# Shared tiles' down products two chunks behind, VectorE's order laid anew, five adding transfers ahead of the roots, in an attention and expert layer

## Chip, cores and metric

One core of one Trainium2 chip. The metric is the device time of one execution in microseconds (us), lower is better.

## The reference

Four sequences of 1024 tokens with D = 256 pass one transformer layer with a norm behind each half:

```python
x = layernorm(x + attention(x))      # 16 heads of 128, causal
x = layernorm(x + ffn(x))
# ffn(x): shared = silu(x @ Ws_gate) * (x @ Ws_up) @ Ws_down          (256 -> 352 -> 256)
#         routed = the top 2 of 8 experts of the same form (256 -> 176 -> 256),
#                  each weighted by its softmax score
```

The layer norm subtracts the mean and divides by sqrt(variance + 1e-5). All is in float32; the kernel splits every operand of a matmul into a high and a low half (float32r) and sums three products, low x high, high x high and high x low.

## The kernel before

Everything is ordered by hand, queue by queue, with semaphores. Each engine works through its own list in order, so an instruction that waits holds all that stand behind it in its list.

**Attention** runs over pairs of heads with a planned order of steps (`TENSOR_ORDER`, `attention_schedule`). A step has a place, and ScalarE and VectorE take their parts of it at that place plus a lag (`SCALAR_LAG`, `VECTOR_LAG`, `engine_order`). What the last pair leaves over runs as `TAIL` (L517 to 520): the turns (transposes) and products of probabilities and values ("pv") of the last unit, and the four outputs ("o", output 0 to 3: the product with w_o, 12 matmuls each, of which the last two need the last unit's head). Turn 0 waits until GpSimd has divided the probabilities by their sums (L1132). VectorE adds every output to the residual stream (L1030) and takes its statistics (`stats`, L316). Then the program block ends, and all engines enter the feed-forward block together.

**Feed-forward** works on tiles of 512 tokens (T0 to T7). Tiles 0 to 3 of the shared expert ("early shared tiles") come first, then the routed rows, then tiles 4 to 7 with the last norm ("last stage").

- A shared tile has three chunks of hidden columns (128, 128, 96). `chunk` on TensorE (L1514) makes gate and up, 6 matmuls each, and then the down product of an earlier chunk (`project_down`, L1497, 12 matmuls). ScalarE makes silu of the gate (`gate_out`, L1636), VectorE multiplies with up (`hidden_out`, L1789), ScalarE takes the high half (`hidden_high`, L1642), VectorE the low half (`hidden_low`, L1795). The gate of chunk k waits for the silu of k-1, its up for the hidden of k-1. The three down products of a tile gather in `yP`; VectorE adds them to the stream (`add_shared`, L1806), and the next tile's first down product waits for that.
- `front` (L1457) transposes a tile's tokens on TensorE; `high` (ScalarE, L1630) and `low` (VectorE, L1751) split them. F6 and F7 are the fronts of the router for the last two tiles, whose attention norm ScalarE makes here (L337), four blocks for each. `logits`, `shift_scores`, 15 `pick_part`s, `rank` and 6 `place_part`s give each token's two slots (L468, "slot numbers").
- GpSimd sends the rows to their slots by 16 indirect transfers (L485); when all have landed, SyncE loads blocks of 128 rows (L1441) under a table that VectorE makes (`tabulate`). 71 blocks pass a pipeline of turn, gate and up, turn, down, scaling, and an indirect store by GpSimd (L1988). Weights of the experts are split on ScalarE (`act_high`) and VectorE (`weight_low`), between the chunks of the early tiles; piece 5 is the last, and the rows wait for it.
- In the last stage SyncE loads for each tile the rows of the first choice (L1448), GpSimd adds those of the second by an adding transfer (`add_second`, L1993), VectorE adds both to the stream (`add_rows`, L1820) and takes mean and variance (`final_moments`, L1908 to 1916). GpSimd makes the reciprocal root and the offset (`rstd_of`, L2001 and L2003; "root" of a unit), ScalarE norms four blocks (`final_norm`, L1717), SyncE stores them (L1451). Units 0 to 6 are tiles 0 to 6; tile 7 is units 7 and 8. Two result buffers alternate, so the norm of a unit waits for the store of the one two tiles before.

The lists of the last stage in ScalarE's queue, which the change does not touch, are L1721 to 1742:

```python
chunk(5, 1); high("T", 6); chunk(5, 2); final_norm(0); chunk(6, 0); final_norm(1)
chunk(6, 1); high("T", 7); final_norm(2); chunk(6, 2); final_norm(3)
chunk(7, 0); final_norm(4); chunk(7, 1); chunk(7, 2)
```

Of the kernel before, what the change touches and what calls it, by code (L numbers as in the profile page):

```python
# [27 lines left out]
ALU = mybir.AluOpType  # L28
# [460 lines left out]
def layer(nc, query, w_q, b_q, w_k, b_k, w_v, b_v, w_o, b_o, w_router, we_gate, we_up, we_down,  # L489
# [27 lines left out]
    TAIL = outs[:1] + left[:3] + outs[1:2] + left[3:] + outs[2:]  # L517
    assert [s["kind"] for s in left[:4]] == ["turn"] * 3 + ["pv"]
    TAIL = [dict(s, place=k) for k, s in enumerate(TAIL)]
    TAIL += [dict(kind="stats", k=s["j"], place=s["place"] + 2.25) for s in TAIL if s["kind"] == "o"]  # L520
# [740 lines left out]
def feed_forward(nc, rt, raw_shared, shared_gu, xT_rest, w_in, weights, out):  # L1261
# [30 lines left out]
    with ExitStack() as st:  # L1292
# [58 lines left out]
        def tokens(t):  # L1351
# [16 lines left out]
        fin_spread, fin_pow, fin_rstd, result_done = (  # L1368
            sem(n) for n in ("fin_spread", "fin_pow", "fin_rstd", "result_done"))
# [53 lines left out]
        with nc.Block() as block:  # L1423
            @block.sync
            def _(sp):
# [23 lines left out]
                for u, (j, lo, hi) in enumerate(UNITS):  # L1449
                    sp.wait_ge(result_done, u + 1)  # L1450
                    sp.dma_start(flat[:, j * TT + lo:j * TT + hi, :], result[j % 2][:, lo:hi, :]).then_inc(stored[j % 2], 16)  # L1451
# [4 lines left out]
            def _(pe):  # L1456
# [57 lines left out]
                def chunk(t, c):  # L1514

                    n, k = front_no["T", t], SC * t + c
                    if c == 0:
                        if t == 0:
                            pe.wait_ge(rt.shared_in_low, 2)
                        pe.wait_ge(tok_low, DC * n + DC)  # L1520
                    if k == SC * EARLY:
                        pe.wait_ge(r_hid, MOST)
                    elif k:
                        pe.wait_ge(silu_done, k)
                    hidden(gateP, gate_up_parts[0], c, half_of["T", t]).then_inc(gate_full, 1)
# [56 lines left out]
                project_down(0, SC - 1)  # L1582
# [20 lines left out]
                for i in range(MOST + 2):  # L1603
                    if i < MOST:
# [12 lines left out]
                for t in range(EARLY, TILES):  # L1617
                    for c in range(SC):
                        chunk(t, c)
                        if c == 1 and t + 1 < TILES:  # L1620
                            front("T", t + 1)
                project_down(TILES - 1, SC - 1)

            @block.scalar
            def _(act):
# [64 lines left out]
                for i in range(MOST + 2):  # L1690
# [12 lines left out]
                    if i == MOST - 1:  # L1703
                        high("T", EARLY)
# [3 lines left out]
                def final_norm(u):  # L1708
# [7 lines left out]
                    for b in range(lo, hi):  # L1716
# [28 lines left out]
            def _(dve):  # L1745
# [75 lines left out]

                rt.add_moments(dve, LAST)
# [9 lines left out]
                add_shared(0)  # L1832
# [7 lines left out]
                hidden_low(1, 0)  # L1840
                for part in range(3, 9):
# [14 lines left out]
                weight_low(dve, 6)  # L1856
                hidden_low(2, 0)
                add_shared(1)
                hidden_out(2, 1)
                tabulate(0)  # L1860
                hidden_low(2, 1)
                low("T", 3)
                hidden_out(2, 2)
                weight_low(dve, 2)
                hidden_low(2, 2)
                hidden_out(3, 0)
                weight_low(dve, 4)
                hidden_low(3, 0)
                add_shared(2)
                tabulate(1)  # L1870
                hidden_out(3, 1)
                hidden_low(3, 1)
                weight_low(dve, 5)
                chunk(3, 2)
# [11 lines left out]
                for i in range(MOST + 1):  # L1886
# [9 lines left out]
                    if i == MOST - 1:  # L1896
# [20 lines left out]

                chunk(4, 0)
# [3 lines left out]
                hidden_out(5, 0)  # L1922
                add_rows(0)
                hidden_low(5, 0)
                add_shared(4)
                final_moments(0)
                hidden_out(5, 1)
                add_rows(1)
                hidden_low(5, 1)
                low("T", 6)  # L1930
                hidden_out(5, 2)
                final_moments(1)
                hidden_low(5, 2)
                add_rows(2)
                hidden_out(6, 0)
                final_moments(2)
                hidden_low(6, 0)
                add_shared(5)
                hidden_out(6, 1)
                add_rows(3)  # L1940
                hidden_low(6, 1)
                low("T", 7)
                final_moments(3)
                hidden_out(6, 2)
                add_rows(4)
                hidden_low(6, 2)
                final_moments(4)
                hidden_out(7, 0)
                add_rows(5)
                hidden_low(7, 0)  # L1950
                add_shared(6)
                hidden_out(7, 1)
                final_moments(5)
                hidden_low(7, 1)
                add_rows(6)
                hidden_out(7, 2)
                add_rows(7)
                hidden_low(7, 2)
# [4 lines left out]
                final_moments(8)  # L1963

            @block.gpsimd
            def _(pool):
# [76 lines left out]
```

## Time and profile before

| what | value |
|---|---|
| runs (3), median | 2181.55 us |
| lowest and highest | 2178.74 and 2186.47 us |
| the profiled execution, own time | 2184.04 us |
| its span, first to last instruction | 2182.3 us |
| busy: TensorE, VectorE, ScalarE, GpSimd | 98%, 74%, 59%, 38% |
| mean granted TensorE clock | 0.992 |

PE is TensorE, DVE VectorE, ACT ScalarE, POOL GpSimd, SP SyncE; a q behind the name is its instruction queue. "L1030" is line 1030 of the kernel. In a timeline row the first number is the start in us from the span's start, the second the duration, "x2" the number of instructions merged, and the bracket the idle time of the engine before it with what ended it. The profile gives the clock as a share: 1.00 is 2.4 GHz, 0.50 is 1.2 GHz.

### The profile page before, as it was taken

What the parts mean: (1) busy time and instruction counts of PE and PEld (TensorE: products, weight loads), DVE (VectorE), ACT (ScalarE), POOL (GpSimd) and SP (SyncE); (2) the same over time, 40 slices, a digit from 0 to 9 for tenths busy, and PEclk for the clock granted to TensorE, in tenths of its full rate; (3) what the DMA queues carried; (4) which work ended last, traced back from release to release, by engine and by line L of the source; (5) the groups of instructions that cost most, each with busy time, mean ns of one, the idle gap of its engine ahead of it and who ended that gap; (6) DMA issues with size and microseconds to landing.
All of it is one profiled execution on the core that took longest, in us unless ns stands there. A gap on an engine that the chain in (4) does not pass through costs nothing. (4 is left out here: it accounts for less than half of the span.)

```text
span 2182.3 us, 46827 instructions
## 1 busy us (share of the span) xinstructions
PE 2133.1 (98%) x13518; PEld 1916.3 (88%) x13518; DVE 1617.4 (74%) x4665; ACT 1276.9 (59%) x2779; POOL 827.0 (38%) x1023
## 2 busy tenths in 40 slices
PE   8999999999999999999999999999999999889997
PEld 6899998988898889898888898898888998779986
DVE  5777777787777777777778777777777777576657
ACT  4655655565655555656655555656555565556655
POOL 5333333343333543243233633433234532234443
PEclk9999999999999999999999999999999999999999
DMA  3100100100000020100000201000001100233447
GB/s 115 49 20 19 34 20 20 39 21 21 21 16 21 23 73 18 36 21 21 16 21 16 80 25 39 16 21 21 16 16 38 41 10 6 57 108 118 130 141 171
DMA packets 100039, 93.41 MB, mean 43 GB/s; under 512 B 7680, under 2 KB 95376, under 8 KB 99696
## 3 DMA queue, kind: packets, MB, share of 16 engines
q1 hardware_dynamic: 89120, 68.87, 10.9%
q0 software_dynamic: 10704, 21.96, 3.5%
q8 instruction: 100, 1.64, 0.3%
q14 instruction: 115, 0.94, 0.1%
HBM read 66.73 MB, written 25.12 MB: 42 GB/s over the span
## 5 line engine op out<-in xcount | busy, mean ns | idle before, releaser
L1132 POOL TENSOR_SCALAR probs<-probs,inverse 128x128 f32<-128x128 f32 (+7 forms) x512 | 383.2, 751 | 769.7 <-DVE inverse L1050 769.1
L959 ACT ACTIVATE probs<-banks,shift 128x128 f32<-128x128 f32 (+7 forms) x512 | 379.6, 742 | 248.8 <-DVE shift L1044 244.9
L965 ACT ACTIVATE probsT_high<-turnP 128x512 fp32r<-128x512 f32 (+2 forms) x640 | 323.2, 532 | 182.9 <-PE turnP L886 177.1
L1054 DVE TENSOR_TENSOR probsT_low<-turnP,probsT_high 128x512 fp32r<-128x512 f32 (+2 forms) x640 | 375.1, 603 | 22.9 <-ACT probsT_high L965 20.1
L886 PE MATMUL turnP<-ident,probs 128*128 128x128 f32 x2304 | 339.6, 272 | 1.3 <-issue 1.3
L1041 DVE TENSOR_REDUCE row_max<-banks 128x1 f32<-128x128 f32 (+6 forms) x448 | 307.2, 686 | 0.2
L886 PEld LDWEIGHTS turnP<-ident,probs 128*128 128x128 f32 x2304 | 275.8, 140 | 31.7 <-issue 1.7
L803 PE MATMUL unitP<-probsT_high,v_low 128*128 128x512 f32 (+2 forms) x640 | 253.6, 396 | 2.5 <-DVE probsT_low L1054 1.6
L876 PE MATMUL banks<-kT_high,qT_high 128*128 128x512 f32 (+2 forms) x768 | 235.6, 361 | 7.9 <-issue 3.5
L803 PE MATMUL unitP<-probsT_high,v_high 128*128 128x512 f32 (+2 forms) x640 | 230.2, 360 | 0.0
L803 PE MATMUL unitP<-probsT_low,v_high 128*128 128x512 f32 (+2 forms) x640 | 230.1, 360 | 0.0
L876 PE MATMUL banks<-kT_high,qT_low 128*128 128x512 f32 (+2 forms) x768 | 221.4, 342 | 0.0
L876 PE MATMUL banks<-kT_low,qT_high 128*128 128x512 f32 (+2 forms) x768 | 220.9, 342 | 0.0
L803 PE MATMUL banks<-xT_high,wqk_low 128*128 128x512 f32 x512 | 209.0, 408 | 1.4 <-DVE xT_low L1014 0.9
L1038 DVE CUSTOM_DVE_ANT_0 banks<-banks,maskneg 128x128 f32<-128x128 f32 x512 | 150.9, 295 | 76.4 <-PE banks L876 66.9
L803 PE MATMUL banks<-xT_low,wqk_high 128*128 128x512 f32 x512 | 201.9, 394 | 0.0
L803 PE MATMUL banks<-xT_high,wqk_high 128*128 128x512 f32 x512 | 201.7, 394 | 0.0
L1020 DVE SCALAR_TENSOR_TENSOR qT_low<-banks,bias_cols,qT_high 128x512 fp32r<-128x512 f32 x128 | 96.1, 751 | 108.9 <-ACT qT_high L945 108.3
L945 ACT ACTIVATE qT_high<-banks,bias_cols 128x512 fp32r<-128x512 f32 x128 | 88.2, 689 | 119.7 <-PE banks L803 118.4
L803 PE MATMUL banks<-wo_high,headT_low 128*128 128x256 f32 x512 | 151.9, 297 | 4.6 <-DVE headT_low L1059 3.5
L1020 DVE SCALAR_TENSOR_TENSOR kT_low<-banks,bias_cols,kT_high 128x512 fp32r<-128x512 f32 x128 | 96.1, 751 | 78.9 <-ACT kT_high L945 78.9
L876 PEld LDWEIGHTS banks<-kT_low,qT_high 128*128 128x128 f32 x768 | 135.3, 188 | 18.9
(293 smaller groups left out, 5201.3 us busy)
## 6 DMA issues: line engine op xcount, KB each, us to landing
x_stage<-x_disp SPq DMA_DIRECT2D x71, 129.0 KB
raw_wqk<-in_L_attn_w_q SPq DMA_DIRECT2D x64, 128.0 KB, 2.2
raw_wqk<-in_L_attn_w_k SPq DMA_DIRECT2D x64, 128.0 KB, 2.3
raw_wv<-in_L_attn_w_v SPq DMA_DIRECT2D x32, 256.0 KB, 2.7
raw_wo<-in_L_attn_w_o SPq DMA_DIRECT2D x32, 256.0 KB, 2.7
x_stage<-in_L_attn_query SPq DMA_DIRECT2D x8, 512.0 KB, 4.3
stream<-in_L_attn_query SPq DMA_DIRECT2D x4, 1024.0 KB, 6.8
w_routed<-y_rows SPq DMA_DIRECT2D x8, 512.0 KB, 9.5
```

The costliest lines, as they stand in the source:

```text
L803: made = pe.matmul(dst, a[x][ra], b[y][rb], start=first and j == 0, stop=last and j == 2)
L876: made = pe.matmul(slot[:, at0 + lo:at0 + hi], qT[h][x][:, qi * P:(qi + 1) * P], kT[h][y][:, lo:hi], start=j == 0, stop=j == 2)
L886: made = pe.transpose(turned_block(s)[0][:, (i - first) * P:(i - first + 1) * P], probs[g][:, i, kb * P:(kb + 1) * P], ident[:])
L945: act.activation(dst[:, s["part"] * BANK:(s["part"] + 1) * BANK], slot, ACT.Identity, bias=bias_cols[:, "qk".index(kind), head_at(n, s["he ...
L959: act.activation(probs[quad][:, i, 0:keys], slot[:, at0:at0 + keys], ACT.Exp, bias=shift[:, row:row + 1], scale=SCALE, accum_out=row_sum[: ...
L965: act.activation(high, source, ACT.Copy).then_inc(turn_high, 1)
L1020: dve.scalar_tensor_tensor(low[:, r], slot, bias_cols[:, "qk".index(kind), head_at(n, s["head"])], high[:, r].bitcast(F32), ALU.add, ALU.s ...
L1038: made = dve.tensor_tensor_reduce(diagonal, diagonal, maskneg[:], 1.0, -3e38, ALU.add, ALU.max, row_max[:, 0, row:row + 1])
L1041: made = dve.reduce_max(row_max[:, 1, row:row + 1], slot[:, at0:at0 + qi * P], AX.X)
L1054: dve.tensor_tensor(low, source, high.bitcast(F32), ALU.subtract).then_inc(turn_low_done, 1)
L1132: pool.tensor_scalar(r, r, inverse[:, row:row + 1], 1.0, ALU.mult, ALU.mult).then_inc(divided, 1)
```

## The change

On TensorE the down product of chunk k is done behind gate and up of chunk k+2, where it was k+1. In `TAIL` three turns go ahead of output 0 and the products ahead of output 1, and the last statistics move into the next block. VectorE's hand-written order changes in the early tiles and in the last stage. The split of T4 comes one row later on ScalarE and VectorE. The rows wait for the weight pieces 4 and 5 at row 0 and row 2, where they waited for piece 5 ahead of row 0. GpSimd issues five adding transfers ahead of the root of unit 0. VectorE norms the very last block beside ScalarE (`norm_here`), and the last store waits for both.

```diff
-    TAIL = outs[:1] + left[:3] + outs[1:2] + left[3:] + outs[2:]
+    TAIL = left[:3] + outs[:1] + left[3:] + outs[1:]
     assert [s["kind"] for s in left[:4]] == ["turn"] * 3 + ["pv"]
     TAIL = [dict(s, place=k) for k, s in enumerate(TAIL)]
-    TAIL += [dict(kind="stats", k=s["j"], place=s["place"] + 2.25) for s in TAIL if s["kind"] == "o"]
+    TAIL += [dict(kind="stats", k=s["j"], place=s["place"] + 2.25) for s in TAIL if s["kind"] == "o" and s["j"] < 3]
...
                 for u, (j, lo, hi) in enumerate(UNITS):
                     sp.wait_ge(result_done, u + 1)
+                    if u == len(UNITS) - 1:
+                        sp.wait_ge(normed_here, 1)
...
                     hidden(upP, gate_up_parts[1], c, half_of["T", t]).then_inc(up_full, 1)
-                    if k and k != SC and k != SC * EARLY:
-                        project_down((k - 1) // SC, (k - 1) % SC)
+                    if k - SC * EARLY * (t >= EARLY) >= 2:
+                        project_down((k - 2) // SC, (k - 2) % SC)
...
                 front("F", 7)
-                project_down(0, SC - 1)
                 front("T", 1)
...
+                project_down(EARLY - 1, SC - 2)
                 project_down(EARLY - 1, SC - 1)
                 pe.wait_ge(tabled, 2)
-                pe.wait_ge(*lows_after(CONVERTED[-1]))
...
                 for i in range(MOST + 2):
+                    if i == 0:
+                        pe.wait_ge(*lows_after(4))
+                    if i == 2:
+                        pe.wait_ge(*lows_after(5))
...
+                project_down(TILES - 1, SC - 2)
                 project_down(TILES - 1, SC - 1)
```

ScalarE, in the loop over the rows and in `final_norm`:

```diff
                         act.activation(r_hT(i - 1, 0), hTP[(i - 1) % 2], ACT.Copy).then_inc(h_high, 1)
+                    if i == MOST:
+                        high("T", EARLY)
...
-                    if i == MOST - 1:
-                        high("T", EARLY)
...
-                    for b in range(lo, hi):
+                    for b in range(lo, hi - 1 if u == len(UNITS) - 1 else hi):
```

VectorE, with `low("T", EARLY)` from i == MOST - 1 to MOST as on ScalarE, `rt.add_stats(dve, LAST, 3)` ahead of `rt.add_moments`, and the new function:

```diff
+                def norm_here(u):
+                    j, lo, hi = UNITS[u]
+                    dve.wait_ge(fin_rstd, u + 1)
+                    dve.wait_ge(stored[j % 2], 16 * (j // 2))
+                    dve.tensor_scalar(result[j % 2][:, hi - 1, :], stream[:, j * TT + hi - 1, 0:D], rstd[j % 2][:, hi - 1:hi],
+                                      offset[j % 2][:, hi - 1:hi], ALU.mult, ALU.add).then_inc(normed_here, 1)
```

VectorE's two orders in the early tiles, then in the last stage. In the first part `add_shared(0)` moves from behind `low("T", 1)` to behind `hidden_low(1, 0)`, ahead of pick parts 3 to 8; what follows `place_part` becomes, calls of one line in order from left to right:

```python
hidden_out(2, 0); hidden_low(2, 0); tabulate(0); hidden_out(2, 1); add_shared(1); hidden_low(2, 1)
low("T", 3); hidden_out(2, 2); hidden_low(2, 2); weight_low(6); hidden_out(3, 0); hidden_low(3, 0)
weight_low(2); hidden_out(3, 1); add_shared(2); hidden_low(3, 1); tabulate(1); weight_low(4)
chunk(3, 2); weight_low(5); add_shared(3)
```

The last stage after the change (`chunk` is `hidden_out` and `hidden_low`):

```python
chunk(4, 0); chunk(4, 1); low("T", 5); chunk(4, 2); chunk(5, 0); add_rows(0)
hidden_out(5, 1); add_shared(4); hidden_low(5, 1); low("T", 6); final_moments(0)
hidden_out(5, 2); add_rows(1); hidden_low(5, 2); final_moments(1)
hidden_out(6, 0); add_rows(2); hidden_low(6, 0); hidden_out(6, 1); add_shared(5); hidden_low(6, 1)
low("T", 7); final_moments(2); hidden_out(6, 2); add_rows(3); hidden_low(6, 2); final_moments(3)
hidden_out(7, 0); add_rows(4); hidden_low(7, 0); final_moments(4)
hidden_out(7, 1); add_shared(6); hidden_low(7, 1); add_rows(5)
hidden_out(7, 2); add_rows(6); hidden_low(7, 2); final_moments(5); add_rows(7); final_moments(6)
add_last(0); final_moments(7); add_last(1); final_moments(8); norm_here(8)
```

GpSimd's order of adding transfers and roots:

```diff
-                add_second(0)
-                add_second(1)
-                add_second(2)
+                for j in range(5):
+                    add_second(j)
                 rstd_of(0)
-                add_second(3)
+                add_second(5)
                 rstd_of(1)
-                add_second(4)
-                add_second(5)
-                rstd_of(2)
                 add_second(6)
                 add_second(7)
+                rstd_of(2)
```

## Rows read from the trace of the kernel before

**Rows 1.** Windows by stage: stretch, length, each engine's busy us (instructions), clock, DMA share, GB/s

```profile
1888.90:1958.00 69.10, 63.93 (x369) 54.70 (x370) 46.15 (x100) 41.31 (x60) 24.21 (x27) 0.95 0.43 121
1958.00:2111.60 153.60, 150.96 (x1076) 144.74 (x1075) 92.83 (x360) 97.89 (x285) 67.13 (x70) 0.98 0.39 119
...
2130.20:2177.30 47.10, 38.13 (x217) 30.91 (x216) 42.68 (x116) 25.84 (x50) 20.68 (x21) 0.95 0.77 163
```

**Rows 2.** The chain of waits, 2100 to 2182: start, us, what

```profile
2119.52 10.71 DMA w_routed<-y_rows
```

**Rows 3.** Timeline of TensorE, tail of attention: start, us, engine, line, operation, [idle, releaser]

```profile
1869.57 0.36 PE L803 MATMUL banks<-wo_high,headT_low 128*128 128x256 f32 x1 [1.89 <-DVE headT_low L1059]
...
1871.08 1.47 PE L886 MATMUL turnP<-ident,probs 128*128 128x128 f32 x12
1872.30 0.36 PE L803 MATMUL banks<-wo_high,headT_low 128*128 128x256 f32 x1
...
1882.30 0.35 PE L803 MATMUL banks<-wo_high,headT_low 128*128 128x256 f32 x1 [1.66 <-DVE headT_low L1059]
...
1888.92 0.47 PE L1486 MATMUL gateP<-a_tokT_high,xT_low 128*128 128x512 f32 x1 [2.02 <-PEq L734]
```

**Rows 4.** Timeline of GpSimd before the turns

```profile
1866.81 2.16 POOL L1132 TENSOR_SCALAR probs<-probs,inverse 128x896 f32<-128x896 f32 x2 [0.43 <-DVE inverse L1050]
```

**Rows 5.** Windows at the two clock levels, columns as in Rows 1

```profile
1882.30:1885.80 3.50, 3.50 (x17) 3.50 (x18) 0.76 (x2) 0.00 (x0) 0.00 (x0) 0.54 0.00 0
1889.00:1893.30 4.30, 4.30 (x12) 3.42 (x13) 0.63 (x8) 2.68 (x4) 3.42 (x3) 0.60 0.82 228
1893.40:1896.10 2.70, 2.70 (x13) 2.19 (x12) 2.22 (x4) 1.76 (x4) 0.71 (x4) 1.00 1.17 319
```

**Rows 6.** Timeline of VectorE, end of the attention block

```profile
1887.67 0.75 DVE L316 BATCH_NORM_STATS2 a_stats<-stream 128x6 f32<-128x256 f32 x2
```

**Rows 7.** Timeline of TensorE, front F7 and the first gate of chunk(1,0)

```profile
1904.34 1.10 PE L1470 MATMUL aux<-ident,x_stage 128*128 128x128 f32 x8
...
1909.32 0.50 PE L1486 MATMUL gateP<-a_tokT_high,xT_low 128*128 128x512 f32 x1
```

**Rows 8.** Timeline of VectorE, pick parts to slot numbers

```profile
1914.68 0.21 DVE L423 TENSOR_REDUCE a_top<-a_score 128x8 f32<-128x64 f32 x1
...
1916.93 0.69 DVE L1789 TENSOR_TENSOR hidden<-upP,silu 128x512 f32<-128x512 f32 x1 [0.74 <-ACT silu L1636]
...
1925.80 0.17 DVE L468 CAST a_slot_index<-a_slot 128x16 int32<-128x16 f32 x1
```

**Rows 9.** Row loads: SyncE's timeline, TensorE's, and the page's DMA issues

```profile
1953.95 1.51 SPq L1441 DMA_DIRECT2D x_stage<-x_disp  x2
...
1958.05 0.63 PE L1537 MATMUL aux<-ident,x_stage 128*128 128x128 f32 x2
...
raw_wqk<-in_L_attn_w_q SPq DMA_DIRECT2D x64, 128.0 KB, 2.2
```

**Rows 10.** Timeline of TensorE, last routed product

```profile
2110.76 0.38 PE L1569 MATMUL yP<-w_routed,xT_low 128*128 x1 [1.52 <-DVE xT_low L1894]
```

**Rows 11.** Last stage: groups by line and shape of VectorE, and DMA issues

```profile
L1820 DVE TENSOR_TENSOR stream<-w_routed,stream 128x1024 f32<-128x1024 f32 x8 | 9.7, 1216 | 1.4 <-DMA w_routed<-y_rows 1.4
...
out<-x_stage SPq DMA_DIRECT2D x7, 512.0 KB, 3.5
```

**Rows 12.** Timelines of GpSimd, ScalarE and VectorE around norm(3)

```profile
2153.82 2.52 POOL L2001 TENSOR_TENSOR rstd<-spread,a_minus_half 128x4 f32<-128x4 f32 x1 [1.93 <-DVE spread L1916]
...
2158.14 1.01 POOL L2001 TENSOR_TENSOR rstd<-spread,a_minus_half 128x4 f32<-128x4 f32 x1 [1.51 <-DVE spread L1916]
...
2156.66 2.08 ACT L1717 ACTIVATE x_stage<-stream,offset,rstd 128x256 f32<-128x256 f32 x4 [1.67 <-POOL offset L2003]
2158.64 0.57 ACT L1636 ACTIVATE silu<-gateP 128x512 f32<-128x512 f32 x1
...
2159.24 0.69 DVE L1789 TENSOR_TENSOR hidden<-upP,silu 128x512 f32<-128x512 f32 x1 [1.19 <-ACT silu L1636]
```

More of the change, by code:

```diff
@@ L1367, in feed_forward @@
         stored = [sem(f"stored{i}") for i in range(2)]
-        fin_spread, fin_pow, fin_rstd, result_done = (
-            sem(n) for n in ("fin_spread", "fin_pow", "fin_rstd", "result_done"))
+        fin_spread, fin_pow, fin_rstd, result_done, normed_here = (
+            sem(n) for n in ("fin_spread", "fin_pow", "fin_rstd", "result_done", "normed_here"))
         rows_added = sem("rows_added")
@@ L1820, in add_rows @@
                     dve.tensor_tensor(tokens(j), yb[j], tokens(j), ALU.add).then_inc(rows_added, 1)
+                rt.add_stats(dve, LAST, 3)
                 rt.add_moments(dve, LAST)
@@ L1831, in _ @@
                 low("T", 1)
-                add_shared(0)
                 rt.read_logits(dve, LAST, 1, logitB[:, BANK // 2:])
@@ L1840, in _ @@
                 hidden_low(1, 0)
+                add_shared(0)
                 for part in range(3, 9):
@@ L1855, in _ @@
                 hidden_out(2, 0)
-                weight_low(dve, 6)
                 hidden_low(2, 0)
+                tabulate(0)
+                hidden_out(2, 1)
                 add_shared(1)
-                hidden_out(2, 1)
-                tabulate(0)
                 hidden_low(2, 1)
@@ L1863, in _ @@
                 hidden_out(2, 2)
+                hidden_low(2, 2)
+                weight_low(dve, 6)
+                hidden_out(3, 0)
+                hidden_low(3, 0)
                 weight_low(dve, 2)
-                hidden_low(2, 2)
-                hidden_out(3, 0)
+                hidden_out(3, 1)
+                add_shared(2)
+                hidden_low(3, 1)
+                tabulate(1)
                 weight_low(dve, 4)
[L1868 to L1872, printed above, removed]
+                chunk(3, 2)
                 weight_low(dve, 5)
-                chunk(3, 2)
                 add_shared(3)
@@ L1895, in _ @@
                                           ALU.subtract).then_inc(h_low, 1)
-                    if i == MOST - 1:
+                    if i == MOST:
                         low("T", EARLY)
@@ L1921, in _ @@
                 chunk(4, 2)
-                hidden_out(5, 0)
+                chunk(5, 0)
                 add_rows(0)
-                hidden_low(5, 0)
+                hidden_out(5, 1)
                 add_shared(4)
-                final_moments(0)
-                hidden_out(5, 1)
-                add_rows(1)
                 hidden_low(5, 1)
                 low("T", 6)
+                final_moments(0)
                 hidden_out(5, 2)
+                add_rows(1)
+                hidden_low(5, 2)
                 final_moments(1)
-                hidden_low(5, 2)
+                hidden_out(6, 0)
                 add_rows(2)
-                hidden_out(6, 0)
-                final_moments(2)
                 hidden_low(6, 0)
+                hidden_out(6, 1)
                 add_shared(5)
-                hidden_out(6, 1)
-                add_rows(3)
                 hidden_low(6, 1)
                 low("T", 7)
+                final_moments(2)
+                hidden_out(6, 2)
+                add_rows(3)
+                hidden_low(6, 2)
                 final_moments(3)
-                hidden_out(6, 2)
+                hidden_out(7, 0)
                 add_rows(4)
-                hidden_low(6, 2)
+                hidden_low(7, 0)
                 final_moments(4)
-                hidden_out(7, 0)
+                hidden_out(7, 1)
+                add_shared(6)
+                hidden_low(7, 1)
                 add_rows(5)
-                hidden_low(7, 0)
-                add_shared(6)
-                hidden_out(7, 1)
+                hidden_out(7, 2)
+                add_rows(6)
+                hidden_low(7, 2)
                 final_moments(5)
-                hidden_low(7, 1)
-                add_rows(6)
-                hidden_out(7, 2)
                 add_rows(7)
-                hidden_low(7, 2)
                 final_moments(6)
@@ L1963, in _ @@
                 final_moments(8)
+                norm_here(8)
             @block.gpsimd
```

## The prediction

> **What bounds it now.** I read the busy time by stage first [rows 1]. Up to 1866 us the attention loop runs, which the change leaves alone. Of the stages behind it the early shared tiles and the routed rows are TensorE's, busy 63.9 of 69.1 us and 151.0 of 153.6. The last is VectorE's: from 2130.20 to 2177.30 it works 42.7 of 47.1 us and TensorE 38.1. The chain of waits says the same [rows 2]: the adding transfer of tile 0 takes 10.7 us from 2119.52, and from its landing at 2130.23 the chain runs mostly through VectorE. So a microsecond won early counts only as far as it brings that landing forward, and one lost behind it counts whole.
>
> **Tail of attention.** Output 0 waits 1.89 us for VectorE, then runs 1.51, the three turns 1.22, output 1 another 1.5, so the first product starts near 1873.8 [rows 3]. With the turns first, they can start when GpSimd has divided the weights, 1866.81 + 2.16 = 1868.97 [rows 4]; say 1869.05. Then 1.22 + 1.51 puts the products at 1871.8, 2.0 us earlier. The wait of 1.66 before output 2 now holds output 1 (1.5), which leaves 0.15. Outputs 2 and 3 run at the 1.2 GHz level, 0.54 of full speed [rows 5], and last about 4.6 us, from 1882.30 to VectorE's last add, which ends before the stats at 1887.67 [rows 6]; without the 1.66 before them I take full speed, 2 x 1.51 = 3.0, 1.6 less. That is 2.0 + 1.6 = 3.6 us. The moved stats (0.75) leave the path of the block's end, where TensorE waits 2.02: 4.3 us in all. In the next block they push GpSimd's root back by 0.75, which the first norm, behind hidden_high(0,0) on ScalarE, doesn't feel. Bounds: if the clock falls all the same 2.7, and at most 5.
>
> **Early shared tiles.** The first gate and up run at 1.2 GHz, 4.3 us against 2.7 at the full clock [rows 5]: 1.6 us more. One product (1.42) leaves the path to front F6, but F6 needs four norms that ScalarE makes behind hidden(0,0), so about 0.6 of it stays: 4.3 + 1.6 + 0.6 = 6.5 us at F7. From F7 to chunk(1,0) are 4.98 us [rows 7]. A product in between is gone, yet VectorE's low halves of F7 set the time of front T1 and ScalarE's copies that of chunk(1,0), so the 4.98 stay.
> Then part is lost. add_shared(0) now stands ahead of pick parts 3 to 8 and waits for product (0,2), which comes behind chunk (1,1): two gates and ups (2 x 2.8), a product 1.42 and its own 1.58 = 8.6 us after chunk(1,0) starts at 1909.32 - 6.5 = 1902.8. With the add (1.14) the picks begin at 1912.5, not 1914.68. From there to the slot numbers the trace has 11.1 us, of which 0.74 was a wait that is over [rows 8]: 1912.5 + 10.4 = 1922.9, against 1925.80, so 2.9 us remain of 6.5. VectorE stands still some 3.5 us there. GpSimd's 16 sends hang on the slot numbers, and the row loads on their landing: 1953.95 - 2.9 = 1951.05, and 2.2 us as for another load of 128 KB [rows 9] gives row 0 at 1953.2. TensorE took row 0 at 1958.05 and was the late one. With products two chunks behind, the waits before products (2,0), (3,0) go; one of 1 to 2 us stays before (3,2), since weight_low(4) stands before its hidden, and TensorE is ready near 1951. So the rows start at 1953.2: **4.8 us** earlier. Bounds: 2 (the sends don't move) and 6.
>
> **Routed rows.** The 71 rows are TensorE's and don't change. At their end the high and low copies of T4 stood before those of the last row, and the last product waited 1.52 us [rows 10]; now T4's second low half sets chunk(4,0), about 0.55 later: 0.95 won. GpSimd's last send moves by 0.93, since it also queues behind the one before it. The weight waits at rows 0 and 2 cost nothing: those lows are made by then. So the landing comes 4.8 + 0.95 = **5.75 us** earlier, 2124.5, if the transfers keep their 10.7 us.
>
> **Five adds ahead of the roots.** VectorE waited for an adding transfer once, 1.4 us, for tile 0 [rows 11]. Tiles 3 and 4 land earlier and nobody waits for them: 0. The two issues now ahead of root 2 take 2.6 us while VectorE has several us of work before moments(2): 0.
>
> **The last stage.** VectorE's work behind the landing stays 42.7, less hidden_low(5,0), 0.6, which moves ahead: 42.1. The order is what changes. ScalarE's order is as before: norm(0), chunk(6,0), norm(1), chunk(6,1), high T7, norm(2), chunk(6,2), norm(3), chunk(7,0), norm(4), chunk(7,1). VectorE now has moments(2) directly before hidden(6,2), moments(3) before hidden(7,0), moments(4) before hidden(7,1). Each hidden waits for a silu, which stands behind a norm, which waits for GpSimd's root of these very moments. From VectorE's last instruction of the moments: root 1.01 and offset 0.20 with hand-overs 0.25, norm 1.98 to the next start, silu 0.57, hand-over 0.03: 4.1 us in which VectorE has nothing before it in its queue [rows 12]. Before, add_rows(4), hidden(6,2), hidden_low(6,2) and moments(4) lay in this gap, and still 1.19 was waited [rows 12]. So 3 x 4.1 = 12.3. A fourth, smaller one: between moments(1) and hidden(6,1) lie only 0.6 + 1.14 + 0.6 = 2.3, so 1.8, and 3.3 if the root takes its long form of 2.52 [rows 12]; I take 2.2. TensorE idles by the same 4 us three times, so its clock will fall as it did behind 1.66 and 2.02 of idle [rows 3, 5]; on the path that touches gate and up of (7,2) only, 1.6 less about 0.8 of slack: 0.8. The stage lasts 42.1 + 12.3 + 2.2 + 0.8 = 57.4, against 47.0: **+10.4**.
> The root is weighed once more. The same instruction took 1.01 with VectorE idle and 2.52 beside an add of two SBUF operands [rows 12]. The Trainium skill (SBUF — State Buffer, Who interferes with whom) says that a VectorE instruction with two SBUF inputs contends with a GpSimd instruction that reads SBUF, the loser blocking fully. By that the three roots under an idle VectorE are short, and the sum stands; by the long row each costs 1.5 more.
>
> **The end.** norm_here takes one of ScalarE's last two blocks, 0.5 us less; VectorE's own block is no row here, but has half the columns of a hidden (0.69) and so ends beside ScalarE's. But unit 5 is normed later, its store (3.5 us, [rows 11]) must land before norm(7) reuses the buffer, and that holds about 1 us. Together +0.5.
>
> **Sum.** -5.75 + 10.4 + 0.5 = +5.2 us. The profiled execution took 2184.04 (span 2182.3); it would take 2189.2. The median of the runs is 2.5 lower, 2181.55, and would be about **2187**, +0.24%.
>
> **Rivals.**
> A, the long root: if GpSimd takes 2.5 us in all three waits, 4.5 more, +9.7: 2191. For: unit 3's took it. Against: unit 4's, with VectorE idle, took 1.01. It decides from 0.5 us a root. 0.14.
> B, the early gain stays away: the clock falls in the outputs anyway, or stalls before front T1 and chunk (1,2) (some 1.4 us each) pull it down, and the sends move by 1: row 0 at 1955, landing 3.9 earlier at best, +7 to +9: 2190. 0.10.
> C, the other side, faster: VectorE is not held by the norms, because its lead is spent elsewhere and the stage is as work-bound as before. Then the stage could shrink to its work: -5.75 - (47.0 - 42.1) + 0.5 = -10.2; with 2 us of idle left -8.2: 2173.3. It decides at the three places above: under 1 us of wait for each silu. For: products two chunks behind give TensorE slack. Against: the silu's place in ScalarE's queue is fixed. 0.14.
> D, the change not doing what it says: the five early adds and norm_here are worth under 1 us either way; this lies inside each case.
>
> **How the numbers follow.** My forecast has 0.62 and runs from +1 to +9, since the gains before the landing are good to 2 us and the waits behind it to 3. 0.3% is 6.5 us, about what a measurement tells from no change; 0.44 of it lies below and 0.18 above. Slower: 0.18 + 0.14 + 0.10 = 0.42. Faster: 0.11 of C, whose other 0.03 is no change: 0.47. Range 2177 to 2195: from -4.5, part of the way to C, to +13.5, A and B together at part strength.
>
> **What would show it.** Right: idle of VectorE before hidden(6,2), (7,0), (7,1) of about 4 us each, ended by the silu; ScalarE's norms 2 to 4 waiting for GpSimd's offset; about 3.5 us of idle before add_shared(0); row 0 turned near 1953; no 1.5 us before the last routed product; the first add_rows near 2124.5. Wrong: hidden(7,0) straight behind moments(3), or rows that begin at 1957 or later.

## The result, and the profile after

The changed kernel took 2198.18 us (median of 4 runs, 2196.13 to 2198.36), the kernel before 2182.81 beside it: a ratio of 1.0067, 95% interval 1.0053 to 1.0082. The profiled execution took 2198.36 with a span of 2196.6, which is 14.3 us more span than before. The forecast was +5.2. Four stretches in the order of the prediction show where the other 9 come from.

**Attention's end** came as forecast. Timeline of TensorE: start, us, engine, line, operation, [idle before, releaser].

```profile
1869.01 1.53 PE L886 MATMUL turnP<-ident,probs 128*128 128x128 f32 x12 [1.34 <-POOL probs L1132]
...
1880.28 0.36 PE L803 MATMUL banks<-wo_high,headT_low 128*128 128x256 f32 x1 [0.22 <-DVE headT_low L1059]
...
1884.59 0.47 PE L1488 MATMUL gateP<-a_tokT_high,xT_low 128*128 128x512 f32 x1 [1.20 <-PEq L734]
```

The turns start at 1869.01, the wait before output 2 is 0.22 in place of 1.66, and the first gate is 4.33 us earlier than in [rows 3].

**From F7 to the first routed row** the gain was lost. First TensorE's timeline with front F7, front T1 and logits(7), then windows (stretch, length, busy us and instructions of TensorE, its weight loads, VectorE, ScalarE, GpSimd, then clock, DMA share, GB/s).

```profile
1897.95 1.09 PE L1472 MATMUL aux<-ident,x_stage 128*128 128x128 f32 x8
1900.01 1.83 PE L1472 MATMUL aux<-ident,stream 128*128 128x128 f32 x8 [0.98 <-DVE tokT_low L1757]
1901.50 0.36 PE L1482 MATMUL logitB<-a_router,tokT_high 128*128 128x16 f32 x1
```

```profile
1897.90:1900.20 2.30, 1.32 (x12) 1.09 (x12) 1.77 (x5) 1.56 (x3) 0.00 (x0) 1.00 0.00 0
1900.20:1910.40 10.20, 10.20 (x38) 9.03 (x38) 4.10 (x8) 5.38 (x7) 0.00 (x0) 0.50 0.13 30
```

F7 is 6.4 us earlier than in [rows 7]. Then, with no product between F7 and T1, TensorE waits 0.98 us for VectorE's low half, and from 1900.2 it runs 10.2 us at 0.50 of full speed (1.2 GHz), through T1, logits(7) and chunk(1,0). VectorE feels it at the sum of tile 0, which now stands ahead of its picks (columns as on TensorE's timeline):

```profile
1916.17 1.22 DVE L1812 TENSOR_TENSOR stream<-yP,stream 128x1024 f32<-128x1024 f32 x1 [3.60 <-PE yP L1488]
1917.31 0.21 DVE L423 TENSOR_REDUCE a_top<-a_score 128x8 f32<-128x64 f32 x1
...
1927.57 0.17 DVE L468 CAST a_slot_index<-a_slot 128x16 int32<-128x16 f32 x1
...
1939.32 2.51 DVE L1421 TENSOR_TENSOR w_routed<-raw_shared,w_routed 128x1024 fp32r<-128x1024 f32 x2
```

GpSimd's timeline, the column work between its two halves of sends; then SyncE's first row load and TensorE's turn of row 0:

```profile
1938.81 1.79 POOL L475 TENSOR_SCALAR stream<-a_top 128x8 f32<-128x8 f32 x1
1940.85 1.04 POOL L480 TENSOR_SCALAR a_target<-a_target 128x8 f32<-128x8 f32 x1
```

```profile
1956.62 0.38 SPq L1441 DMA_DIRECT2D x_stage<-x_disp  x1
```

```profile
1958.82 0.66 PE L1539 MATMUL aux<-ident,x_stage 128*128 128x128 f32 x2 [3.14 <-DMA x_stage<-x_disp]
```

The slot numbers come 1.8 us later than in [rows 8]. From there to the row load are 29.05 us, before 28.15. The two GpSimd instructions now take 1.79 and 1.04 beside VectorE's low halves (hidden_low, then weight_low(6)); the kernel before has them as

```profile
1937.61 0.24 POOL L475 TENSOR_SCALAR stream<-a_top 128x8 f32<-128x8 f32 x1
...
1938.08 0.20 POOL L480 TENSOR_SCALAR a_target<-a_target 128x8 f32<-128x8 f32 x1
```

Whether they make the 0.9 us is taken up below. Row 0 is turned 0.77 later than in [rows 9].

**The rows and the transfers.** From row 0 to the first pair transfer are 156.65 us, before 157.55; the 1.52 of [rows 10] is gone. Chain of waits (start, us, what):

```profile
2115.47 4.78 DMA w_routed<-y_rows
...
2120.55 10.77 DMA w_routed<-y_rows
```

The same row in the kernel before:

```profile
2115.60 3.63 DMA w_routed<-y_rows
```

The first pair transfer took 4.8 us, where before it took 3.6, and the adding transfer 10.77, near the 10.71 of [rows 2]. It lands at 2131.32, 1.09 later than before.

**The last stage** is the same work with more waiting. Windows by stage, columns as above, from the landing to the last spread, and VectorE's waits there (what waited, for what: us in all, times, longest):

```profile
2131.30:2191.60 60.30, 40.17 (x204) 32.32 (x202) 42.53 (x115) 25.00 (x47) 16.70 (x19) 0.85 0.57 121
```

```profile
DVE hidden L1795 <- ACT silu L1642: 15.0, 5, 4.0
...
DVE hidden L1795 <- PE upP L1488: 2.0, 1, 2.0
```

60.3 us against 47.1 [rows 1], VectorE's own work 42.5 against 42.7, TensorE's clock 0.85 against 0.95. One of the three waits of 4 us, from the end of moments(2) to hidden(6,2), on the three engines' timelines:

```profile
2153.59 0.16 DVE L1923 TENSOR_SCALAR spread<-moments 128x4 f32<-128x4 f32 x1
2157.76 0.69 DVE L1795 TENSOR_TENSOR hidden<-upP,silu 96x512 f32<-96x512 f32 x1 [4.00 <-ACT silu L1642]
```

```profile
2138.19 2.54 POOL L2015 TENSOR_TENSOR rstd<-spread,a_minus_half 128x4 f32<-128x4 f32 x1 [10.31 <-DVE spread L1923]
...
2153.84 1.02 POOL L2015 TENSOR_TENSOR rstd<-spread,a_minus_half 128x4 f32<-128x4 f32 x1 [5.75 <-DVE spread L1923]
2154.95 0.19 POOL L2017 TENSOR_TENSOR offset<-neg_mean,rstd 128x4 f32<-128x4 f32 x1
```

```profile
2155.17 2.07 ACT L1723 ACTIVATE x_stage<-stream,offset,rstd 128x256 f32<-128x256 f32 x4 [4.71 <-POOL offset L2017]
2157.15 0.57 ACT L1642 ACTIVATE silu<-gateP 96x512 f32<-96x512 f32 x1
```

Read across: spread ends at 2153.75, root 1.02, offset 0.19, norm from 2155.17, silu at 2157.15, hidden at 2157.76. VectorE has nothing to do in between, since everything it could do stands behind that hidden.

**The end**: VectorE's last spread is done at 2191.58 and the span ends 5.0 us later, as before.

### The profile page after: what moved, and what is told of

It reads as the page before. It is cut to its first block and busy times, and to the rows that moved or that the text cites. A ratio compares the mean times of both kernels' runs of the same rounds, so it can differ in the third digit from the quotient of the medians.

```text
span 2196.6 us, 46828 instructions
## 1 busy us (share of the span) xinstructions
PE 2136.7 (97%) x13518; PEld 1918.7 (87%) x13518; DVE 1618.7 (74%) x4666; ACT 1274.6 (58%) x2778; POOL 824.3 (38%) x1023
```

## The experiments

Times are medians; each ratio is to the kernel before, run on the same chip at the same time, whose median was 2181.5 to 2183.0. The first table has the totals and the half clock (1 minus the granted clock, doubled, over the 16 us that begin 13 us behind the first gate); the second the stages, from the timelines of one profiled execution each. A: first gate to row 0's turn. B: to the first pair transfer's issue. C: to the first adding transfer's landing. D: to VectorE's last spread. "Slots": first gate to slot numbers, part of A. A stage can differ by 2 us between two executions: mix and mix_act_only are the same code up to the very last block's norm, and are 1.9 apart in A and 0.8 in C.

| kernel | us | ratio, 95% interval | half clock, us |
|---|---|---|---|
| before | 2182.8 | 1 | 0 |
| after | 2198.2 | 1.0067, 1.0053 to 1.0082 | 10.2 |
| early_before | 2190.6 | 1.0035, 1.0022 to 1.0047 | 0 |
| fill_t1 | 2191.1 | 1.0039, 1.0025 to 1.0053 | 0 |
| fill_one | 2192.2 | 1.0054, 1.0039 to 1.0069 | 0 |
| shared_behind | 2192.2 | 1.0053, 1.0036 to 1.0070 | 3.5 |
| late_before | 2183.7 | 1.0008, 0.9999 to 1.0018 | 6.7 |
| norms_later | 2183.2 | 1.0004, 0.9994 to 1.0013 | 6.7 |
| norms_34 | 2188.2 | 1.0034, 1.0020 to 1.0047 | 3.5 |
| dve_late | 2186.2 | 1.0019, 1.0008 to 1.0030 | 3.5 |
| tail_only | 2177.8 | 0.9985, 0.9976 to 0.9995 | 0 |
| tail_split | 2176.7 | 0.9975, 0.9965 to 0.9984 | 0 |
| fill_norms | 2177.2 | 0.9976, 0.9966 to 0.9986 | 0 |
| fn_pool | 2177.2 | 0.9977, 0.9967 to 0.9986 | 0 |
| fn_lag_one | 2186.5 | 1.0016, 1.0006 to 1.0025 | 0 |
| mix | 2176.6 | 0.9982, 0.9973 to 0.9991 | 0 |
| mix_act_only | 2177.2 | 0.9980, 0.9971 to 0.9989 | 0 |

| kernel | slots | A | B | C | D |
|---|---|---|---|---|---|
| before | 36.9 | 69.1 | 157.6 | 14.6 | 47.0 |
| after | 43.0 | 74.2 | 156.7 | 15.9 | 60.3 |
| early_before | 35.3 | 68.5 | 155.1 | 16.7 | 60.3 |
| fill_t1 | 36.4 | 67.7 | 156.4 | 16.0 | 60.0 |
| fill_one | 37.1 | 68.3 | 156.2 | 16.0 | 60.1 |
| shared_behind | 37.2 | 68.4 | 156.9 | 16.0 | 59.3 |
| late_before | 41.5 | 72.7 | 156.6 | 17.0 | 48.3 |
| norms_later | 41.5 | 72.9 | 156.7 | 16.7 | 46.4 |
| norms_34 | 39.9 | 71.3 | 156.0 | 17.3 | 53.0 |
| dve_late | 39.9 | 71.0 | 156.2 | 15.5 | 47.9 |
| tail_only | 35.3 | 66.2 | 157.8 | 14.7 | 46.5 |
| tail_split | 35.3 | 66.1 | 156.5 | 15.3 | 46.7 |
| fill_norms | 36.4 | 67.8 | 156.1 | 16.6 | 46.4 |
| fn_pool | 36.4 | 67.5 | 156.0 | 15.9 | 46.4 |
| fn_lag_one | 36.4 | 67.4 | 156.7 | 15.8 | 58.2 |
| mix | 35.3 | 67.9 | 156.4 | 16.1 | 45.8 |
| mix_act_only | 35.3 | 66.0 | 156.7 | 16.8 | 45.8 |

**Which half holds the loss.** Two kernels put one half back each. late_before, with the orders of before on VectorE and GpSimd from `chunk(4, 0)` on, and on TensorE:

```diff
-                    if k - SC * EARLY * (t >= EARLY) >= 2:
+                    if t >= EARLY and k > SC * EARLY:
+                        project_down((k - 1) // SC, (k - 1) % SC)
+                    if t < EARLY and k >= 2:
                         project_down((k - 2) // SC, (k - 2) % SC)
```

early_before, with VectorE's order of before up to `add_shared(3)`, and on TensorE:

```diff
-                    if k - SC * EARLY * (t >= EARLY) >= 2:
+                    if t >= EARLY and k - SC * EARLY >= 2:
                         project_down((k - 2) // SC, (k - 2) % SC)
+                    if t < EARLY and k and k != SC:
+                        project_down((k - 1) // SC, (k - 1) % SC)
...
                 front("F", 7)
+                project_down(0, SC - 1)
                 front("T", 1)
```

> The changed kernel with the last stage (from tile 4 on) laid as before: TensorE's products one chunk behind, VectorE's and GpSimd's orders of before; VectorE's norm of the last block stays. If the last stage's own layout costs what the two traces differ by between the first adding transfer's landing and the last spread (60.2 against 46.9 us), the time falls by 13 us, to about 2185. If the loss came from outside (the rows, the transfers' landing), it stays at 2195 or more.

> The changed kernel with its middle (tiles 0 to 3) laid as before on TensorE and VectorE; attention's end and the last stage stay as changed. If the clock fell at T1 because a product no longer stands between F7 and T1, no low stretch is in the records at T1 or logits(7), row 0 is turned near 1953.8 instead of 1958.8, and the time is about 2193. Rival: the gain of attention's end is lost here in any layout (a low stretch somewhere else ahead of row 0), row 0 stays at 1957 or later and the time at 2197 to 2199.

Both came as their theory had it: 14.5 us off with the last stage as before (D 60.3 to 48.3), 7.6 off with the middle as before (A 74.2 to 68.5, no half clock). There are two separate losses. By the traces D of late_before shrank by 11.9; 1.5 lie in A, ahead of its edit, where the half clock was shorter.

**The norms.** The smallest edit of the last stage:

```diff
                 chunk(5, 2)
-                final_norm(0)
                 chunk(6, 0)
-                final_norm(1)
+                final_norm(0)
                 chunk(6, 1)
                 high("T", 7)
-                final_norm(2)
+                final_norm(1)
                 chunk(6, 2)
-                final_norm(3)
+                final_norm(2)
                 chunk(7, 0)
-                final_norm(4)
+                final_norm(3)
                 chunk(7, 1)
+                final_norm(4)
```

> The changed kernel with ScalarE's norm of output tiles 0 to 4 each one chunk later in its own order, nothing else. Theory: VectorE's waits for the silu behind a norm (2.1, 4.0, 4.0 and 4.0 us at chunks (6,1), (6,2), (7,0), (7,1)) come from moments and norm standing one behind the other, and go: some 12 us less, about 2186. Rival: the products two chunks behind set the pace of the last stage, and the wait only moves from silu to TensorE's products: 2 us less or nothing.

> The changed kernel with only ScalarE's norms of output tiles 3 and 4 one chunk later. If each of the waits stands by itself, those of 4.0 us ahead of hidden(7,0) and (7,1) go, those at (6,1) and (6,2) stay, and 7 to 8 us of the 15.0 come back: about 2190.5. Rival: the waits are one phase error that the first of them sets and the next hand on; then the wait moves on to another silu or product, and the time stays over 2194.

The first took 15.0 us off and D fell to 46.4, by 13.9. Its waits of VectorE from the landing on (columns as before), and ScalarE's timeline around the silu of chunk (6,2), which now stands behind norm(1), and the silu of (7,0), which stands behind norm(2):

```profile
DVE hidden L1796 <- ACT silu L1642: 2.6, 2, 1.4
DVE stream L1813 <- PE yP L1488: 1.0, 1, 1.0
```

```profile
2146.57 2.08 ACT L1723 ACTIVATE x_stage<-stream,offset,rstd 128x256 f32<-128x256 f32 x4
2148.54 0.58 ACT L1642 ACTIVATE silu<-gateP 96x512 f32<-96x512 f32 x1
...
2152.89 2.08 ACT L1723 ACTIVATE x_stage<-stream,offset,rstd 128x256 f32<-128x256 f32 x4 [1.67 <-POOL offset L2018]
```

Norm(1) has its offset long since and doesn't wait. Norm(2) still waits 1.67 us for GpSimd, but VectorE has hidden(6,2) and more to do meanwhile, and hidden(7,0) waits 1.19. 17.0 us of waits in this stage became 3.6. With norms 3 and 4 alone D is 53.0, 7.3 less: the 4.0 ahead of hidden(7,0) and (7,1) and the 2.0 ahead of (7,2) went, the 4.0 ahead of hidden(6,2) stayed. The waits for silu stand each by itself, and the rival of one handed-on phase error fell; 1.2 us ahead of hidden(7,0) and 1.2 at two shared sums, all for TensorE, are what that trace has in their place.

**VectorE's order and the two chunks.** dve_late gives VectorE its order of before behind the rows, and nothing else:

```diff
-                chunk(5, 0)
+                hidden_out(5, 0)
                 add_rows(0)
-                hidden_out(5, 1)
+                hidden_low(5, 0)
                 add_shared(4)
+                final_moments(0)
+                hidden_out(5, 1)
...
```

fn_lag_one is fill_norms (below) with TensorE's products of tiles 4 to 7 one chunk behind, in VectorE's changed order; fn_pool is fill_norms with GpSimd's order of before.

```diff
-                    if k - SC * EARLY * (t >= EARLY) >= 2 and k not in (3, 4):
+                    if t < EARLY and k >= 2 and k not in (3, 4):
                         project_down((k - 2) // SC, (k - 2) % SC)
+                    if k > SC * EARLY:
+                        project_down((k - 1) // SC, (k - 1) % SC)
```

> The changed kernel with VectorE's order of the last stage as before (norm of the last block kept), TensorE's products still two chunks behind and GpSimd's order as changed. If VectorE's order by itself makes the loss, 11 to 14 us go (about 2185 to 2187). Rival: the order of before fits only products one chunk behind; the shared sums of tiles 4, 5 and 6 then wait for products that TensorE issues behind the next gate and up, 3 to 4 us each, and the time stays at 2193 or more.

> The same best kernel with TensorE's products of tiles 4 to 7 one chunk behind as before. If the two chunks are what keeps VectorE fed, up to 3 us are lost (2180); if they cost something, as much is won; theory: neither, within 1 us, as VectorE's waits for products are under 1.5 us in all in both.

> The best kernel so far (both products in the gap, norms one chunk later: 2177.2) with GpSimd's order of adding transfers and roots as before. If five adding transfers issued ahead of the roots help or harm the last stage, it moves by 1 us or more; theory: VectorE's work is the bound there and it stays within 1 us.

VectorE's order by itself took 12 us off (D 47.9, in a trace of its fastest execution, 2180.9); its rival had up to 4 us lost at each of the shared sums, and the trace has 1.3 and 2.2 at two of them. The second expectation was wrong: one chunk behind costs 9.2 us with the changed order. Timelines of TensorE and of VectorE in fn_lag_one:

```profile
2164.55 0.55 PE L1488 MATMUL yP<-shared_down_high,xT_low 128*128 128x256 f32 x1 [3.21 <-DVE stream L1816]
```

```profile
2171.84 0.69 DVE L1799 TENSOR_TENSOR hidden<-upP,silu 96x512 f32<-96x512 f32 x1 [5.71 <-PE upP L1488]
```

The product of the next tile waits for VectorE's shared sum (3.2 us here, 3.6 and 2.1 at the two tiles before), the next gate stands behind it, and VectorE waits for that. By these rows the new place of add_shared needs the two chunks; add_shared wasn't moved by itself, and the trace is of the slowest execution (2190.1). GpSimd's order was worth nothing (2177.2 both ways).

**The gap between F7 and T1.**

```diff
                 front("F", 7)
+                project_down(0, 1)
+                project_down(0, 2)
                 front("T", 1)
```

Chunks (1,0) and (1,1) then carry no product; fill_one has only the first line and leaves (0,2) in chunk (1,1). shared_behind leaves TensorE as changed and moves a line of VectorE's:

```diff
                 hidden_low(1, 0)
-                add_shared(0)
...
                 for part in range(9, 12):
                     rt.pick_part(dve, LAST, part)
                 hidden_low(1, 1)
+                add_shared(0)
```

> The changed kernel with the products (0,1) and (0,2) on TensorE between the turns F7 and T1 (chunks (1,0) and (1,1) then carry none); VectorE unchanged. Theory: no low clock at T1 to chunk (1,0), row 0 some 4.7 us earlier (near 1954), the time about 2193.5. Rival: the clock falls all the same, or VectorE's shared sum ahead of its picks holds row 0: 2197 to 2198.

> The changed kernel with only the product (0,1) between F7 and T1; (0,2) stays in chunk (1,1), so VectorE's sum of tile 0 still stops ahead of the picks. If one product in the gap is enough to keep the clock up, no half clock at T1 and logits(7), the wait of some 3.5 us stays, slot numbers 38.5 to 39.5 us behind the first gate (43.0 in the changed kernel, 36.4 with both products), and the time is about 2194. Rival: the gap needs both; the clock falls for 3 to 10 us as in every kernel without a product there: 2196 to 2198.

> The changed kernel with VectorE's shared sum of tile 0 behind twelve of the picks and hidden_low(1,1) in place of ahead of nine; TensorE unchanged. If the 7.1 us of the filled gap were the clock's 4.7 us and the wait of the picks for product (0,2) the rest, the low clock at T1 stays, the wait of 3.6 us goes, and the time falls by 2 to 3 us, to about 2195.5. If the wait is hidden behind TensorE's slow stretch, nothing: 2198.

Timeline of TensorE in fill_t1, where nothing waits, and its window that answers to the changed kernel's:

```profile
1897.53 1.09 PE L1472 MATMUL aux<-ident,x_stage 128*128 128x128 f32 x8
1898.37 0.36 PE L1488 MATMUL yP<-shared_down_high,hid_low 128*128 128x256 f32 x1
...
1901.32 1.04 PE L1472 MATMUL aux<-ident,stream 128*128 128x128 f32 x8
```

```profile
1897.16:1913.16 16.00, 15.29 (x101) 13.42 (x101) 11.58 (x29) 11.23 (x16) 0.00 (x0) 1.00 0.24 57
```

Either product form keeps the full clock, and each of the three edits alone brings the slot numbers 5.8 to 6.6 us forward. They don't add up, since they sit on one path: the picks wait for product (0,2), and the half clock delays that product. shared_behind removes the wait and has still 3.5 us of half clock, which then costs almost nothing (slots 37.2). dve_late and norms_34 have the same 3.5 us with the wait: 39.9, so the wait is worth 2.8 there; the other 3.1 of shared_behind's 5.8 lie between two lengths of the half clock, 3.5 and 10.2 us, which the edit doesn't set. How it would do at 10.2 no trace shows. fill_one's wait came out at 2.08, not 3.5: it had been priced with (0,1) still ahead of (0,2) in chunk (1,0).

**The same code once more.**

> The changed kernel once more, unchanged. Theory: the clock falls at T1 or logits(7) again, for somewhere between 3 and 10 us, VectorE waits 3.5 to 3.8 us ahead of the sum of tile 0, and the slot numbers come 39.9 to 43.0 us behind the first gate. Rival: the fall at T1 was chance, and this run shows full clock there.

It took 2197.9, with 10.2 us of half clock, a wait of 3.61 and slot numbers at 43.0. Windows of this kernel and of dve_late, whose code is the same up to here:

```profile
1896.85:1912.85 16.00, 15.02 (x69) 13.30 (x69) 7.95 (x17) 9.43 (x13) 0.00 (x0) 0.68 0.24 57
```

```profile
1896.46:1912.46 16.00, 15.03 (x92) 13.22 (x92) 8.38 (x18) 10.32 (x14) 0.00 (x0) 0.89 0.22 57
```

The seven profiled executions without a product in the gap (the changed kernel twice) all had the clock fall here, for 3.5, 6.7 or 10.2 us, with slot numbers at 39.9, 41.5 and 43.0 where VectorE waits. The eleven with a product there (before among them) had none. A profile is one execution of each, so how often each length comes is open.

**The parts that help, and the best kernel.** tail_only is the kernel before with attention's end of the change; tail_split adds only T4 behind the last row's hidden. fill_norms is the changed kernel with fill_t1 and norms_later together, mix has the middle of before and the later norms; mix_act_only leaves norm_here out of it. tail_only in two lines, the split's on ScalarE (VectorE's `low` likewise):

```diff
-    TAIL = outs[:1] + left[:3] + outs[1:2] + left[3:] + outs[2:]
+    TAIL = left[:3] + outs[:1] + left[3:] + outs[1:]
...
+                rt.add_stats(dve, LAST, 3)
                 rt.add_moments(dve, LAST)
...
+                    if i == MOST:
+                        high("T", EARLY)
...
-                    if i == MOST - 1:
-                        high("T", EARLY)
```

> The kernel before with attention's last outputs and turns laid as in the change, nothing else. The prediction gave this 4.3 us at the first gate, a clock gain beyond it, and less behind it. Theory: with the middle of before the gain comes through to the rows and the landing and the time is 4 to 6 us under the kernel before. Rival: it is lost on the way, as the prediction's second rival had it: within 1 us of before.

> The kernel before with attention's end as changed and ScalarE's and VectorE's share of T4 moved behind the last row's hidden, nothing else. The prediction gave the rows' end 0.95 us. Theory: it shortens the way from row 0 to the last pair transfer's issue by 1 us, and the first pair transfer then takes longer than 3.6 us, so that nothing is left: 2177 to 2178.5, as with attention's end alone (2177.8). Rival: the gain comes through, 2176.5 to 2177.

> Both single edits at once: the products (0,1) and (0,2) between F7 and T1, and ScalarE's norms one chunk later. The first alone took 7.1 us off the changed kernel, the second 15.0 us. If they are separate losses they add: 2198.2 - 7.1 - 15.0 = 2176.1, 0.3% below the kernel before. Rival: the earlier rows only make the last stage wait for the adding transfers, as they do not move with the rows: 2180 to 2183.

> Middle (tiles 0 to 3) as before, attention's end, rows' end and last stage as changed, ScalarE's norms one chunk later. Sum of the single effects: 2190.6 - 15.0 = 2175.6, some 6 to 7 us under the kernel before, about as the kernel with both products in the gap (2177.2). Rival: both forms meet the same bound and it is 2177 to 2178.

> The same kernel with the last block's norm on ScalarE as before instead of VectorE. From the last spread to the end it was 5.0 us with VectorE's norm and 5.1 without: no difference beyond 0.5 us. Rival: ScalarE's two norms in a row cost one of them more, 0.5 to 1 us.

Attention's end alone takes 3 us by the ratio (4.8 by the medians) off the kernel before; with T4 split, 5.5 by the ratio. The median of tail_split, 2176.7, is where its rival had it, but the two intervals overlap, so that the split gains is not shown; in the two traces it shortens B by 1.3 and lengthens C by 0.65. fill_norms is near the plain sum of its two edits (2176.1 forecast, 2177.2 measured), so the rival of transfers that don't move fell. mix (2176.6) came between its plain sum, 2175.6, and its rival's 2177. mix and mix_act_only differ by less than their spread: norm_here gives nothing that can be measured. Five kernels meet at 2176.6 to 2177.2, 0.2% under the kernel before, with D at 45.8 to 46.7 us in each trace; none of them shows a gain from the two chunks or the early adding transfers.

## Why the prediction was wrong

The direction was right, the size was not: +14.3 us of span against +5.2, outside the range.

- **Attention's end**: 4.3 forecast, 4.33 measured. F7 6.5 forecast, 6.4 measured.
- **"The 4.98 stay"** is the step that failed. They became 6.96, for T1 and logits(7) ran at half clock. The 8.6 us from chunk(1,0) to the sum of tile 0 became 11.3, for the same reason. Together 4.6 us: slot numbers 2.9 earlier forecast, 1.8 later measured. The picks behind it took 10.3 us, 10.4 forecast. The prediction gave a product taken from the path no price but a gain; here it was what kept TensorE busy. Its rival B named this place and a pull on the clock, but gave the landing 3.9 us "at best", and it came 1.09 late. The prediction's own sign of being wrong, rows that begin at 1957 or later, came (1958.82). Its 3.5 us of idle ahead of add_shared(0) came as 3.60 in part by luck: the product took 2.7 us longer from chunk(1,0) on than forecast, but VectorE had itself just waited 2.93 us for the slow up product of (1,0).
- **The sends**: nothing forecast, 0.9 measured. early_before and tail_only, with VectorE's order of before, have 28.0 us from slot numbers to row load; fill_t1, fill_one, shared_behind and dve_late 29.0 to 29.2. So it belongs to VectorE's new order in the middle. The stretched column work isn't enough as the cause: tail_only has it too, 2.02 us in place of 0.20, and still only 28.0 in all. Which part of the order costs the 0.9 stays open. GpSimd's timeline in tail_only:

```profile
1931.89 2.02 POOL L480 TENSOR_SCALAR a_target<-a_target 128x8 f32<-128x8 f32 x1
```

- **Rows' end**: 0.95 forecast, 0.90 measured, 1.3 in tail_split alone; B runs from 156.0 to 156.9 in the twelve traces with VectorE's new order in the middle, so that the nearness is partly luck. The moved waits for weight pieces 4 and 5 weren't tried alone. The transfer ahead of the landing took 1.2 of it back. All three traces with T4 in its old place or alone split have C at 14.6, 14.7 and 15.3, all others 15.5 to 17.3. Why it lengthens stays open.
- **The landing**: 5.75 earlier forecast, 1.09 later measured. 4.6 + 0.9 + 1.2 and 0.1 of small terms make the 6.8 between them.
- **The last stage**: right in its mechanism, 57.4 against 60.3 in size. The three waits were 12.0 (12.3 forecast). The terms beside them were mis-sized: hidden(6,0) and (6,1) 0.95 + 2.08 (2.2), the half clock before hidden(7,2) 2.0 (0.8), VectorE's work 42.5 (42.1), and 0.7 of hand-overs that the stage of before had too and the sum left out.
- **The long root** (rival A) did not come where VectorE was idle: 1.02, 1.01, 1.01. Beside VectorE's add_rows(1) a root took 2.54 (unit 0), beside add_rows(7) 1.91 (unit 5):

```profile
2184.66 1.91 POOL L2015 TENSOR_TENSOR rstd<-spread,a_minus_half 128x4 f32<-128x4 f32 x1 [12.69 <-DVE spread L1923]
```

Unit 1's took 1.49 with VectorE idle at first and then in a product that reads PSUM, which these rows don't explain. The long ones agree with the Trainium skill (SBUF — State Buffer, Who interferes with whom), which has VectorE's two-input instructions contend with GpSimd's reads; so do the 1.79 and 1.04 us of column work beside hidden_low and weight_low(6).

- **The end**: +0.5 forecast, 0.0 measured; norm(7) waited 0.8 us for the store, but that didn't lengthen the end. **Five adds ahead**: nothing, as forecast. **Faster** (rival C) fell: two chunks behind gave VectorE no work in the three gaps.

## What to carry to other kernels

Before moving work off the engine that sets the pace, look at what it filled: a product taken from between two waits cost more in clock and in the wait behind it than it saved. When one engine computes what a second turns into what a third puts ahead of the first one's next input, count that loop whole (here 4.0 us, of which no busy row shows more than 2.1) and place the third engine's step one unit later; that one edit was worth 15 us. And treat an order that is laid out on several queues as one thing: the sums moved without the two chunks made D 58.2 us, the chunks without the sums 47.9, both or neither 45.8 to 48.3 once the norms were out of the way. So here the sums need the chunks, and the chunks don't need the sums.

## What the runs showed of the hardware

- One wait of 0.98 us between short matmuls (turns and logits of 16 columns) was followed by 3.5, 6.7 or 10.2 us at 1.2 GHz, in the same code. The Trainium skill (TensorE: Matmul & The Clock Gate, Part 1) says that the number of matmuls at the low clock when a kernel starts varies from run to run of the same kernel. The runs here show such a variation in the middle of one, and what hangs on it where another engine waits for TensorE: slot numbers at 39.9, 41.5 and 43.0 us.
- Half clock costs little by itself where nobody waits for TensorE: with 3.5 us of it shared_behind's slot numbers came 0.8 us behind fill_t1's.
- A GpSimd instruction of 8 columns took 1.79 us in place of 0.24 beside VectorE subtractions with two SBUF operands.
- The first adding transfer took 10.3 to 11.5 us with five issued ahead of the first root, and 10.7 to 11.0 with three.
